# Folding the edge keys before extraction and taking the clamped edges in before the gathers

### Which function is being tuned?

```
src = concat(edge_index[0], loops); dst = concat(edge_index[1], loops)   # ids 0..16383, M = 4096 tokens
e = leaky_relu(a_src[src] + a_dst[dst], 0.2)
e_max = segment_max(e, dst, M); ee = exp(e - e_max[dst])
denom = segment_sum(ee, dst, M); alpha = ee / (denom[dst] + 1e-16)
agg = segment_sum(h[src] * alpha, dst, M) + b_gat
scores = layernorm(agg) -> mean over heads; top 2 of 4 experts, softmax weights
out = sum over experts of weight * (gelu(x @ W1 + b1) @ W2 + b2)
```

### What was edited?

The source list is loaded first and shifted while the destinations load. The keys are inverted and folded four times into larger and smaller halves (1024, 512, 256, 128); all 128 of the last larger half are kept and 16, 24, 32 and 40 are taken from the smaller halves, so 240 unsorted keys a row are sent and there is no merge. Features are made before the convolution's sums, and eight more protein banks go into the show loop. Clamped keys are formed in fp32 and folded to 640 places at step 31 of the show loop, in place of sweeps of 768 places partly during the gathers. What the shows give is extracted from plain columns, to 288 candidates where there were 384 places. The histogram has five blocks instead of six; scan 0 moves before block 4, scans 1 and 2 behind the histogram. The diff, cut to its core:

```diff
-CH1, TAKE1 = 128, 24
-NCH1 = EC // CH1
-W1 = NCH1 * TAKE1
+FOLDS = (1024, 512, 256, 128)
+TAKES = (16, 24, 32, 40)
+LIST = FOLDS[-1] + sum(TAKES)
 SLOTS = 176
-CH2, TAKE2 = 128, 40
 Y2 = P * 8
-NCH2 = Y2 // CH2
-W2 = NCH2 * TAKE2
+TAKE23, TAKE4 = 24, 8
+W2 = 2 * P + TAKE23 + TAKE4
+EMPTY = float(NODES * NODES)
 RPG = 2
 FEATS = 8
 RPT = P // FEATS
 PENALTY = 2.0 ** 17
-CH3, TAKE3 = 128, 48
-NCH3 = EC // CH3
-W3 = NCH3 * TAKE3
+KEPT3 = 512 + 24 + 8 + 24 + 16 + 8
+W3 = 640
 OHC = 128
 OHB = W3 // OHC
...
 WEIGH_FROM, WEIGH_EACH = 5, 12
-DSLOT_AT = (4, 7, 9, 20)
-MORE_AT = 6
 PARTS = (0, 112, 152, SLOTS)
 SOMETIMES = (160, 168)
 OUT_PARTS = (0, 11, 21, NC)
-SCAN_BEFORE = (1, 2, 2)
...
-    EARLY = NX + NCP + 8
-    BANK_EVERY, BLOCK_EVERY = 2, 2
-    AT_TURN_AB, AT_BLOCKS, AT_SUM, AT_CENTER, AT_SUMSQ, AT_SCALE, AT_TURN_NB = 16, 17, 34, 36, 40, 44, 46
-    AT_LAS = (48, 50, 52, 54)
-    AT_UPDATE = (50, 52, 54, 56)
-    AT_TOKENS, AT_TOKEN_SQUARES = 58, (61, 62)
-    AT_TOKEN_SCALE, AT_ROWS = 0, 8
+    EARLY = NX + NCP
+    BANK_EVERY, BLOCK_EVERY = 2, 1
+    AT_CLAMPED = 31
+    AT_TURN_AB, AT_BLOCKS, AT_SUM, AT_CENTER, AT_SUMSQ, AT_SCALE, AT_TURN_NB = 33, 34, 43, 45, 47, 49, 50
+    AT_LAS = (52, 53, 54, 55)
+    AT_UPDATE = (54, 55, 56, 57)
+    AT_TOKENS, AT_TOKEN_SQUARES = 58, (60, 61)
+    AT_ROWS = 8
...
+        sp.dma_start(esrc, edges[0].rearrange("(p c) -> p c", p=P)).then_inc(src_in, 16)
         sp.dma_start(edst, edges[1].rearrange("(p c) -> p c", p=P)).then_inc(edges_in, 16)
-        sp.dma_start(esrc, edges[0].rearrange("(p c) -> p c", p=P)).then_inc(edges_in, 16)
...
-        act.wait_ge(keys_ready, 1)
-        a_.activation(yscratch, work, ACT.Sign, accum_out=counts[:, 0:1]).then_inc(keys_counted, 1)
-        act.wait_ge(consts, 1)
-        act.wait_ge(edges_in, 32)
-        a_.activation(dst_next, edst, ACT.Identity, bias=limits[:, 0:1])
-        a_.activation(clamped, esrc, ACT.Sign, bias=limits[:, 1:2]).then_inc(act_, t.up())
-        a_.activation(dst_ok, edst, ACT.Sign, bias=limits[:, 2:3], scale=-1.0).then_inc(act_, t.up())
+        act.wait_ge(limits_set, 3)
+        act.wait_ge(edges_in, 16)
+        a_.activation(dst_left, edst, ACT.Relu, bias=limits[:, 1:2], scale=-1.0).then_inc(act_, t.up())
         act.wait_ge(act_, t.n)
-        a_.activation(clamped, clamped, ACT.Relu)
-        a_.activation(dst_ok, dst_ok, ACT.Relu).then_inc(clamped_parts, 1)
+        a_.activation(yscratch, dst_left, ACT.Sign, accum_out=counts[:, 0:1]).then_inc(clamped_parts, 1)
...
-        act.wait_ge(scratch_free, 1)
-        act.wait_ge(keys_counted, 1)
-        a_.activation(yscratch, clamped, ACT.Sign, accum_out=counts[:, 3:4]).then_inc(keys_counted, 1)
...
             for r in range(RPG):
                 row = RPG * m + r
-                ps, keys = bank[4 + m % 2][:, SLOTS * r:SLOTS * (r + 1)], turned_feats[:, row // RPT, :]
+                ps, keys = bank[4 + m % 2][:, LIST * r:LIST * (r + 1)], turned_feats[:, row // RPT, :]
                 mm = p_.matmul(ps, owner_w[:, row % RPT, :], keys, start=True, stop=True, skip_group_check=True)
...
-        dve.wait_ge(edges_in, 32)
-        v.tensor_scalar(plain_src, esrc, float(LAST), None, ALU.is_lt).then_inc(vec, t.up())
-        v.scalar_tensor_tensor(ktmp, edst, float(NODES), esrc, ALU.mult, ALU.add).then_inc(vec, t.up())
-        dve.wait_ge(vec, t.n - 1)
-        v.scalar_tensor_tensor(plain, edst, float(NODES), plain_src, ALU.is_lt, ALU.mult).then_inc(vec, t.up())
-        settle()
-        v.scalar_tensor_tensor(work, ktmp, 1.0, plain, ALU.add, ALU.mult).then_inc(keys_ready, 1)
+        dve.wait_ge(src_in, 16)
+        v.tensor_scalar(src_less, esrc, -EMPTY, None, ALU.add).then_inc(src_shifted, 1)
+        dve.wait_ge(src_shifted, 1)
+        dve.wait_ge(edges_in, 16)
+        v.scalar_tensor_tensor(ktmp, edst, -float(NODES), src_less, ALU.mult, ALU.subtract).then_inc(vec, t.up())
+        settle()
+        v.scalar_tensor_tensor(work, esrc, float(LAST), ktmp, ALU.is_lt, ALU.mult).then_inc(vec, t.up())
+        settle()
+        for n, width in enumerate(FOLDS):
+            source = work if n == 0 else larger_of[n - 1]
+            larger = larger_of[n] if width > FOLDS[-1] else cand1[:, 0:width]
+            a, b = source[:, 0:width], source[:, width:2 * width]
+            v.tensor_tensor(larger, a, b, ALU.max).then_inc(vec, t.up())
+            v.tensor_tensor(smaller_of[n], a, b, ALU.min).then_inc(*((keys_folded, 1) if n == 0 else (vec, t.up())))
+            settle()
+        dve.wait_ge(clamped_parts, 1)
+        v.scalar_tensor_tensor(left, esrc, float(LAST), dst_left, ALU.is_ge, ALU.mult).then_inc(vec, t.up())
         total(0)
         total(1)
...
-        def compact(source, dest, width, chunks, take, first=None, between=None, rounds=None):
...
-        dve.wait_ge(keys_ready, 1)
-        compact(work, cand1[:, :], CH1, NCH1, TAKE1, first=lambda: dve.wait_ge(keys_counted, 1))
+        def sweep_keys(r, replace):
+            taken = FOLDS[-1]
+            for n, (take, width) in enumerate(zip(TAKES, FOLDS)):
+                if r < take // 8:
+                    top = cand1[:, taken + 8 * r:taken + 8 * r + 8]
+                    if not replace:
+                        v.max(top, smaller_of[n]).then_inc(vec, t.up())
+                    elif r < take // 8 - 1:
+                        v.match_replace(smaller_of[n], top, smaller_of[n], NONE).then_inc(vec, t.up())
+                taken += take
+            settle()
+        dve.wait_ge(keys_folded, 1)
+        sweep_keys(0, False)
+        sweep_keys(0, True)
         total_sq(0)
         total_sq(1)
+        sweep_keys(1, False)
         dve.wait_ge(std_x, 1)
         v.reciprocal(xr[:, 1], xr[:, 0]).then_inc(vec, t.up())
         settle()
         v.scalar_tensor_tensor(xr[:, 2], tssq[:, 0:XT], 1.0 / E, xr[:, 1], ALU.mult, ALU.mult).then_inc(vec, t.up())
         settle()
         v.tensor_tensor(xr[:, 2], xr[:, 2], xr[:, 1], ALU.mult).then_inc(var2_x, 1)
+        sweep_keys(1, True)
         dve.wait_ge(std2_x, 1)
         v.reciprocal(xr[:, 3], xr[:, 3]).then_inc(vec, t.up())
         settle()
         v.tensor_tensor(trstd[:, 0:XT], xr[:, 1], xr[:, 3], ALU.mult).then_inc(rstd, 1)
+        sweep_keys(2, False)
+        sweep_keys(2, True)
+        sweep_keys(3, False)
+        sweep_keys(3, True)
+        sweep_keys(4, False)
...
+        def make_features():
...
+        make_features()
...
+        for n in range(NX, EARLY):
+            read_bank(n)
...
-        read_after = (5, 6, 7, 8, 10, 11, 13, 14, 16, 17, 19, 20)
-        merge(cand1, sent, lambda r: read_bank(NX + read_after.index(r)) if r in read_after else None)
...
-        dve.wait_ge(keys_counted, 2)
-        dve.wait_ge(normed, len(groups))
-        compact(clamped, ccand, CH3, NCH3, TAKE3, rounds=range(1))
+        def clamped_rest():
+            def halves(ap):
+                return ap[:, 0:ap.shape[1] // 2], ap[:, ap.shape[1] // 2:]
+            def split(larger, smaller, a, b):
+                v.tensor_tensor(larger, a, b, ALU.max).then_inc(vec, t.up())
+                v.tensor_tensor(smaller, a, b, ALU.min).then_inc(vec, t.up())
+            dve.wait_ge(normed, len(groups))
+            split(hp1, hq1, *halves(left))
+            settle()
+            split(hp2, hq2, *halves(hp1))
+            split(hr, fs, *halves(hq1))
+            settle()
+            split(ccand[:, 0:256], hq3, *halves(hp2))
+            split(hx, fy, hq2, hr)
+            settle()
+            split(hx1, fx2, *halves(hx))
+            v.memset(ccand[:, KEPT3:W3], 0.0).then_inc(vec, t.up())
+            settle()
+            split(hm, hn, hq3, hx1)
+            settle()
+            split(ccand[:, 256:384], hb, *halves(hm))
+            split(hz, fw, *halves(hn))
+            settle()
+            split(ccand[:, 384:512], fc, hb, hz)
+            settle()
+            for r in range(3):
+                taken = 512
+                for source, take in CLAMPED_TAKES:
+                    if r < take // 8:
+                        v.max(ccand[:, taken + 8 * r:taken + 8 * r + 8], source).then_inc(vec, t.up())
+                    taken += take
+                settle()
+                taken = 512
+                for source, take in CLAMPED_TAKES:
+                    if r < take // 8 - 1:
+                        v.match_replace(source, ccand[:, taken + 8 * r:taken + 8 * r + 8], source, NONE).then_inc(vec, t.up())
+                    taken += take
+                settle()
...
             for r in range(RPG):
                 k = RPG * m + r
-                v.max(coll[:, 8 * k:8 * k + 8], bank[4 + m % 2][:, SLOTS * r:SLOTS * (r + 1)]) \
+                v.max(coll[:, 8 * k:8 * k + 8], bank[4 + m % 2][:, LIST * r:LIST * (r + 1)]) \
                     .then_inc(*((vec, t.up()) if r < RPG - 1 else (keys_taken, 1)))
...
             if m == 1:
                 compound_diagonals()
+            elif m == AT_CLAMPED:
+                clamped_rest()
...
```

(168 more changed lines are left out.)

### Where does the old version spend its time?

The page is one execution under the profiler, slowest core; times in us unless marked ns, Lnnn a source line. Parts: engine busy times, 40 slices in busy tenths (PEclk is TensorE's granted clock), DMA queues, the critical chain, the costliest instruction groups (busy, mean ns, idle before and its releaser), DMA issues. The chain is left out here.

```text
span 689.3 us, 4407 instructions
## 1 busy us (share of the span) xinstructions
PE 285.8 (41%) x1195; PEld 167.4 (24%) x1195; DVE 442.2 (64%) x1112; ACT 158.4 (23%) x304; POOL 283.0 (41%) x289
## 2 busy tenths in 40 slices
PE   0027794796738502220211111124084684799000
PEld 0012363583424100000000000001053452476000
DVE  6997889778799984111261121199999960550897
ACT  0725542222023416332202130337000000000100
POOL 9766591001000677777776776000000177000053
PEclk9999978697656855555555555556555555555555
DMA  9910000000000001100010111000001110000001
GB/s 233 219 26 0 0 1 22 21 1 1 0 1 24 9 10 10 10 10 10 11 10 9 11 10 9 0 0 0 0 1 80 47 11 9 2 1 0 1 0 61
DMA packets 28701, 15.20 MB, mean 22 GB/s; under 512 B 24020, under 2 KB 27172, under 8 KB 28164
## 3 DMA queue, kind: packets, MB, share of 16 engines
q1 hardware_dynamic: 20836, 11.96, 7.0%
q0 software_dynamic: 6608, 2.82, 4.6%
q10 hardware_dynamic: 1232, 0.13, 0.2%
HBM read 10.93 MB, written 3.96 MB: 22 GB/s over the span
## 5 line engine op out<-in xcount | busy, mean ns | idle before, releaser
L545 POOL DMA_INDIRECT stage_c<-node_rows,senti x160 | 151.1, 945 | 116.8 <-DVE senti L1339 66.6
L961 PE MATMUL bank<-stage_a 128*128 128x128 bf16 x384 | 99.3, 434 | 59.2 <-DVE stage_a L1418 44.2
L961 PEld LDWEIGHTS bank<-stage_a 128*128 128x128 bf16 x384 | 67.6, 177 | 90.7 <-DVE stage_a L1418 45.4
L936 PE MATMUL bank<-xnT,w1s 64*128 64x512 f32 x64 | 28.5, 982 | 138.5 <-remote 51.8
L561 POOL DMA_INDIRECT stage_c<-slot_rows,taili x32 | 30.2, 944 | 130.3 <-DMA slot_rows<-stage_c 120.9
L1418 DVE TENSOR_TENSOR stage_a<-bank,bdc 128x8192 bf16<-128x8192 bf16 x12 | 52.5, 4423 | 32.2 <-remote 29.7
L737 ACT ACTIVATE stage_a<-stage_a,rows 128x176 f32<-128x176 bf16 x128 | 46.1, 433 | 53.7 <-DVE stage_a L1363 23.4
L1083 DVE MATCH_REPLACE8 stage_c<-stats,stage_c 128x128 f32<-128x128 f32 x80 | 22.0, 286 | 52.1 <-issue 52.1
L1073 DVE MAX8 stats<-stage_c 128x8 f32<-128x128 f32 x96 | 23.2, 294 | 44.6 <-DVE stats L1073 22.1
L936 PEld LDWEIGHTS bank<-xnT,w1s 64*128 64x128 f32 x64 | 7.1, 269 | 144.8 <-remote 52.5
L1302 DVE MAX8 stage_c<-bank 128x8 f32<-128x176 f32 x128 | 34.9, 332 | 8.3 <-PE bank L896 7.9
(11 more groups left out here) (331 smaller groups left out, 687.6 us busy)
## 6 DMA issues: line engine op xcount, KB each, us to landing
stage_a<-in_L_conv_protein_pair SPq DMA_DIRECT2D x8, 512.0 KB, 8.0
stage_c<-node_rows,senti POOLq DMA_INDIRECT x160
stage_c<-in_L_ffn_edge_index SPq DMA_DIRECT2D x2, 1024.0 KB, 6.7
slot_rows<-stage_c SPq DMA_DIRECT2D x1, 1344.0 KB, 4.6
xin<-in_x SPq DMA_DIRECT2D x1, 1024.0 KB, 12.4
out<-xin SPq DMA_DIRECT2D x2, 352.0 KB, 2.7
stage_c<-slot_rows,taili POOLq DMA_INDIRECT x32
slot_rows<-stage_c SPq DMA_DIRECT2D x1, 480.0 KB, 2.5
```

The source lines that it names most:

```text
L545: g.indirect_dma_start(out=gath[:, l, :], out_offset=None, in_=node_rows[:, :], in_offset=bass.IndirectOffsetOnAxis(ap=locali[:, 2, l:l + ...
L936: mm = p_.matmul(bank[q][:, :], w1s[E * q:E * (q + 1), e, :], xnT[E * q:E * (q + 1), 4 * b:4 * b + 4, :].rearrange("p t n -> p (t n)"), st ...
L961: mm = p_.matmul(pair_ps, high[:, :, c], low[:, :, c], start=(b == 0 and c == 0), stop=(b == OHB - 1 and c == PAIRS - 1))
```

### How fast was the old version?

| | us |
|---|---|
| median of three (all) | 692.47 (692.47, 700.23, 688.0) |
| the profiled execution, its span | 691.56, 689.3 |
| show loop on VectorE, first and last max8 start | 126.2, 195.9 |
| first and last of 160 gathers issued by GpSimd | 226.0, 426.4 |
| fourth `dslot` begins, ends | 484.8, 494.3 |
| last one-hot matmul ends | 636.3 |
| first and last of 32 tail gathers issued | 548.2, 586.9 |
| closing part after the tails begins | 642.3 |
| busy: PE / DVE / ACT / POOL | 285.8 / 442.2 / 158.4 / 283.0 |

### What was predicted before the run?

Bounds in turn: VectorE to the first gather, gathers with weighing to the fourth dslot, then the histogram and what follows. Terms 474 + 93 + 5 + 17 + 44 + 47 gave 680 us (682 with 2 beside the span); predicted 680, range 648 to 698.

### What happened to the run time?

The changed kernel takes 37,623.05 us (median of ten runs, 37,611.18 to 37,632.57), the kernel before 689.93 us (ten runs): a ratio of 54.54, with a 95% interval of 54.47 to 54.62. Forecast were 680 us, with 648 to 698 as the range.

The account below looks back on a forecast made before the run.

Parts of the forecast that it names:

- strongest way to the other side: Whole kernel: gathers alone set the crawl, weighing gains only 8 us, serial scans and tails cost 61; 700 us, no separate chance.
- first gather: End of the VectorE-bound stage: issued at about 229 us against 226 before, called no gain.
- from there to the end of the fourth head sum: Gathers with weighing beside them: fourth dslot ends 245 us after the first gather, at 474, where it took 268.
- histogram, five blocks: After the fourth dslot: five blocks of 16 us each, matmuls about 0.25 us, ending near 567; 93 in the sum.
- scores, scans 1 and 2, storing, tails: Behind the histogram: 5 us, then 17 for scans 1 and 2, then 44 for storing and tails formerly hidden.
- close: Last stage of the kernel, after the tails: 47 us.
- 29 saved ahead of the show loop: Before the show loop: first merge gone, about 26 us with its waits, and the clamped folds' old first round, 3 us.
- 44 added in it: Show loop: longer shown lists 9 us, eight protein banks 18 us, clamped folds 17 us.
- 12 saved behind it: After the show loop: later extraction saves about 12 us, though node rows are made later in the merge.
- the clamped folds: In the show loop: an estimated 17 us added, less 3 us of their old first round.
- the crawl: TensorE and ScalarE slow during gathers: ScalarE waits 10 us for one result, 8.3 us for a dslot held by VectorE's sweeps.
- the weighing start 12 us earlier: Gather stage: weighing starts about 12 us earlier relative to the gathers, helping the fourth dslot end at 245 us instead of 268.

### Why was the prediction wrong?

**The step that failed: the sum priced one straight path.** The prediction added up folds, show loop, gathers, weighing, histogram and tails, and its strongest way to the other side was a slower version of the same path, 700 us. Both kernels also carry a general loop, which they enter when the edges that they counted are fewer than those of the list; its price stood in the sum at nothing, without a reason. The prediction never asked whether the places that the change gives the clamped edges hold all of them, though it counted the folds as a price and the shorter histogram as a gain. They don't hold them. The main cause of the measured outcome is that the folds of the clamped keys lose 21 of 49,244 edges, so that the kernel's own count raises a flag and the general loop runs over all 2048 columns: 37,614 us of span, of which 36,894 are above the 719.8 us that the same kernel spans with enough places taken. With room in all three arrays that overflowed, the time fell from 37,623 to 721.7 us; with one of them still short, 3 edges in two rows, it stayed at 38,149 us; and the unchanged kernel, cut from 48 to 32 places per chunk so that 141 edges are lost, took 37,548 us.

**Why the places ran out.** A chunk of 128 keys holds 24 clamped edges on average, with a binomial spread of 4.4; 48 places are 5.4 spreads above the mean, and the fullest of 2048 chunks holds 38. The smaller halves of a fold aren't chunks of the list: a place there is filled when both of its partners are, and after two or three folds the halves depend on each other. Counted on the input, the array that gives 24 holds 15.9 on average with a spread of 4.0, the one that gives 8 holds 3.2 with 1.9, the one that gives 16 holds 11.4 with 3.0: room for 1.5 to 2.5 spreads, over 128 rows. The folds of the plain keys have more room: their fullest rows hold 11, 15, 23 and 36 where 16, 24, 32 and 40 are taken. Nor was space the limit: the change fills 592 of the 640 places, and the kernel that takes enough fills 616.

**Apart from the loop, the forecast was 40 us short of the path.** By the span of 719.8 us of the kernel with enough places, term by term:

| term | forecast | measured |
|---|---|---|
| first gather | 229 | 250.4 |
| from there to the end of the fourth head sum | 245 | 263.7 |
| histogram, five blocks | 93 | 92 |
| scores, scans 1 and 2, storing, tails | 66 | 66.6 |
| close | 47 | 47.1 |

The last three held. The first gather was forecast 3 us later than before (29 saved ahead of the show loop, 44 added in it, 12 saved behind it) and came 24.4 us later (in the changed kernel itself 31, see the last part). By VectorE's timeline the loop began 27.9 us earlier, but it grew from 70.3 to 129.0 us, by 58.7, and what lies behind it took 6.4 us less.

In the loop the clamped folds were sized well: priced at 17 us, they took 16.1 in the changed kernel and 18.5 with the larger takes. But the eight convolution blocks right after them had no term, and they slowed down. These rows of that kernel are the folds, with TensorE idle, and the blocks behind them (length, PE, PEld, DVE, ACT, POOL, granted clock, DMA share, GB/s):

```profile
145.00:164.00 19.00, 1.11 (x10) 0.65 (x7) 18.55 (x53) 1.09 (x2) 0.00 (x0) 0.65 0.00 0
164.00:186.00 22.00, 20.56 (x102) 19.21 (x102) 8.57 (x25) 0.00 (x0) 1.60 (x1) 0.50 0.01 1
```

VectorE works 18.55 of 19 us, and TensorE, which has nothing to show, leaves that stretch at a granted clock of 0.50 (1.2 GHz). The kernel before did its blocks at 1.00 (2.4 GHz):

```profile
147.00:159.00 12.00, 11.09 (x111) 10.36 (x111) 9.35 (x35) 0.00 (x0) 1.84 (x2) 1.00 0.01 2
```

A matmul takes 0.20 us on average in the second of the three rows and 0.10 in the third. A block now takes 2.39 us, beside two shown rows, where it took 1.38 beside four: over eight blocks 8 us at least. Another 7 us went into four copies of the compound diagonals, 8.79 us where they had taken 1.55, as they fell among GpSimd's masks (see the last part).

Behind the loop the extraction was indeed shorter, but the node rows, which the change forms later in the merge, were not priced. The first gather had its index at 239.9 us and then waited for the store of the node rows, formed at 247.2 (timelines of VectorE and GpSimd):

```profile
239.74 0.18 DVE L1398 TENSOR_SCALAR senti<-senti 128x32 int32<-128x32 int32 x1
...
245.96 1.22 DVE L1341 TENSOR_REDUCE rows<-stage_a 128x256 f32<-128x1024 f32 x1
...
250.35 1.09 POOL L544 DMA_INDIRECT stage_c<-node_rows,senti  x1 [63.70 <-DMA node_rows<-rows]
```

In the kernel before it was the index that released it:

```profile
225.98 1.09 POOL L545 DMA_INDIRECT stage_c<-node_rows,senti  x1 [66.56 <-DVE senti L1339]
```

**The removed sweeps did not quicken the crawl.** While the gathers run, ScalarE gets through its weighing only in bursts. The prediction gave VectorE's sweeps a share in this and expected 23 us from their removal. In the kernel with enough places the sweeps are gone and VectorE does nothing for 158 us, but late in the gathers the bursts come 33.6 us apart, as they did before. First two bursts of the kernel before, by ScalarE's timeline, then the chain of waits and the busy times of the other:

```profile
375.80 4.08 ACT L737 ACTIVATE stage_a<-stage_a,rows 128x176 f32<-128x176 bf16 x12
...
409.40 4.08 ACT L737 ACTIVATE stage_a<-stage_a,rows 128x176 f32<-128x176 bf16 x12
```

```profile
332.00 3.75 ACT stage_a L727 x11
...
365.60 3.75 ACT stage_a L727 x11
...
399.20 3.75 ACT stage_a L727 x11
```

```profile
300.00:350.00 50.00, 7.29 (x17) 2.02 (x16) 0.00 (x0) 10.64 (x27) 37.81 (x41) 0.50 0.10 10
350.00:400.00 50.00, 8.11 (x21) 2.78 (x22) 0.00 (x0) 8.83 (x22) 36.47 (x40) 0.50 0.10 9
```

The gathers are the likely pace, as the last one is issued at 450.7 us and from 476.9 on the bursts come 6.2 us apart. But no run left the gathers out.

The prediction also let the weighing start 12 us earlier relative to the gathers. VectorE had its part of that ready 12 us earlier, but ScalarE began 48.4 us after the first gather, where it had been 29.5, because expert work that stands ahead of the weighing in its order had fallen into the crawl. The first burst in the kernel before, then in the one with enough places:

```profile
255.50 4.09 ACT L737 ACTIVATE stage_a<-stage_a,rows 128x176 f32<-128x176 bf16 x12 [23.39 <-DVE stage_a L1363]
```

```profile
298.28 0.60 ACT L719 ACTIVATE stage_b<-bank 128x512 f32<-128x512 f32 x1 [10.51 <-remote]
298.77 4.08 ACT L727 ACTIVATE stage_a<-stage_a,rows 128x176 f32<-128x176 bf16 x12
```

The fourth sum ended 263.7 us after the first gather where it had been 268.3, a gain of 4.6 us and not 23; in the profiled execution with the scans put back, which is the same kernel up to there, it ended after 268.9, with no gain. The prediction's own way to the other side gave the weighing 8 us only and named 700 us for it (its terms add up to 697: 229, 260, 93, 5, 61, 47 and 2 beside the span). The path came out above even that, because the first gather is 24 us later than before where 3 were forecast.

**The serial scans and tails were rightly seen as a cost.** With the scans back inside the histogram the kernel with enough places took 705.1 us (700.4 and 709.9) instead of 721.7, so the new order costs about 17 us net. In the two profiled executions what follows the histogram falls from 113.7 to 53.0 us, and the histogram grows from 92 to 126.5, as two more scans stand between its blocks and its matmuls are slow while the tails are fetched: 26 us less from the fourth sum to the end. Even so the time is 1.019 of the kernel before, with an interval of 1.008 to 1.031.

### What carries over to other kernels?

Where a change alters how many candidates are kept, and a count guards them, the first question is not what the new extraction costs but whether the count still comes out: tally the fullest row of every array on the real input against what is taken, before any microsecond is added up. A kernel with a guarded general path has two times, and here 3 lost edges of 49,244 were enough to decide between them. When work leaves an engine that was busy in a slow stage, look for what paces that stage with the engine idle before booking a gain.

### What did the runs show of the hardware?

A VectorE copy can take several times its length beside GpSimd. The four copies of the compound diagonals took 1.55 us before, with GpSimd idle, and 7.73 us in the changed kernel, where they fell among GpSimd's masks; the timelines of VectorE before and after, then GpSimd after:

```profile
129.82 1.55 DVE L1220 COPY bdc<-cpk 32x256 f32<-32x256 f32 x4
```

```profile
113.61 7.73 DVE L1267 COPY bdc<-cpk 32x256 f32<-32x256 f32 x4
```

```profile
112.13 2.86 POOL L529 TENSOR_TENSOR stage_b<-stage_b,mask 128x1024 f32<-128x1024 f32 x1
114.96 2.04 POOL L531 TENSOR_TENSOR stage_b<-stage_b,mask 128x1024 f32<-128x1024 f32 x1
116.97 3.75 POOL L532 TENSOR_TENSOR stage_b<-stage_b,mask 128x2048 f32<-128x2048 f32 x1
```

The copies end at 121.3 us, just behind the last mask at 120.7. In the three other runs of the changed order they took 8.79, 9.20 and 10.70 us. The Trainium skill, page "SBUF — State Buffer", section "Who interferes with whom", says that a copy in a two-port mode and a GpSimd instruction take one shared pair of ports in turn, and whoever comes second waits for the other's whole instruction; the trace agrees, with 7.73 us against 1.55, though no row names the mode in which the copies ran.

While a stream of indirect loads runs, TensorE issues a matmul only every 1.4 to 2.8 us where it needs 0.25, and no row names what it waits for. With the scans put back, the 32 tail gathers are issued from 573.2 to 611.9 us and the slow matmuls lie between 598 and 618; in the kernel before, they are issued from 548.2 to 586.9 and the slow matmuls lie between 573 and 593. So the effect sets in 25 us after the first of them and ends 6 us after the last. What holds the instructions back was not tried here.

A granted clock of 1.00 can stand beside matmuls of two lengths. Before the show loop the same 32 fp32 matmuls took 26.4 us in the changed kernel and 18.2 with enough places, as in the kernel before; groups of TensorE, changed kernel first:

```profile
L799 PE MATMUL bank<-bdz,tT 128*128 128x384 f32 x32 | 26.4, 927 | 0.0
```

```profile
L799 PE MATMUL bank<-bdz,tT 128*128 128x384 f32 x32 | 18.2, 658 | 0.0
```

From 66 to 80 us both traces show a granted clock of 1.00, while two of these matmuls take 1.65 us in the one and 0.91 in the other. Nothing that the two kernels do up to there differs, and the changed kernel then begins its show loop at 110.7 us instead of 98.3 and its gathers at 257.2 instead of 250.4. Why was not tried; it means that a clock row is best read beside the length of a matmul.
